# CIN tower with an MLP on one core: programs written out without loops, the third layer in eight pieces

## The diff under test

Each engine's program is written out for all 32 groups, with no loop and no register, and the semaphores' values are constants. The turns of the first layer on PE come after other slots (`P_SLOTS`); the slots in which DVE makes their products stay. The third layer of a quarter is cut into eight pieces of five matmuls, one after each of the chunks 15 to 22 of the next quarter's first group; one of the five chunk banks is held for its sum meanwhile, and the chunks turn through the other four. The four parts of the MLP's first layer follow after chunks 22 and 23, those of its second after 26 and 27, its output after 31; each takes its bank in the same turn as a chunk. h1 and z2 have buffers of their own instead of a part of `gram`. After the last group the order of work is about as before, on whatever banks come next. The table of the dense input is fetched by the queue of SP instead of ACT's.

```diff
@@ -83,24 +84,69 @@
 
 XA_SLOT = 1
 PAIR_SLOTS = [2, 7, 9, 12, 17, 19, 22]
-P_SLOTS = [6, 8, 12, 15, 20, 22, 25]
+P_SLOTS = [7, 12, 14, 17, 22, 24, 27]
 X1_SLOT_SCA, X1_SLOT_VEC, Z0_SLOT_VEC = 30, 34, 37
-MLP_TILE = 1
 
 SUM_AT = 4
 GRAM_AT = 4
 X0T_TILE = 3
 X0T_AT = TB * (M + 1)
 LOOKUPS = [2, 4, 4]
-FREE = 4
+
+
+Z2_SLOTS = [15, 16, 17, 18, 19, 20, 21, 22]
+H1_SLOTS = [22, 22, 23, 23]
+H2_SLOTS = [26, 27]
+OUT_SLOT = 31
+NH1, NH2 = H1 // 128, H2 // 128
+
+
+def top_after(g, s):
+
+    if g == 0 or g % QG:
+        return []
+    q = g // QG - 1
+    made = [("z2", q, 0)] if s == Z2_SLOTS[-1] else []
+    made += [("h1", q, o) for o in range(NH1) if s == H1_SLOTS[o]]
+    made += [("h2", q, o) for o in range(NH2) if s == H2_SLOTS[o]]
+    return made + ([("out", q, 0)] if s == OUT_SLOT else [])
+
+
+
+MADE = []
+for _g in range(NG):
+    for _s in range(NY):
+        MADE += [("y", _g, _s)] + top_after(_g, _s)
+MADE += [("z2", NQ - 1, 0)] + [("h1", NQ - 1, o) for o in range(NH1)]
+MADE += [("h2", NQ - 1, o) for o in range(NH2)] + [("out", NQ - 1, 0)]
+PLACE = {w: u for u, w in enumerate(MADE)}
+
+
+BANK, BEFORE = {}, {}
+_turn = collections.deque((b, None) for b in range(YB))
+for _w in MADE:
+    if _w[0] == "y" and _w[1] and _w[1] % QG == 0 and _w[2] == Z2_SLOTS[0] + 1:
+        _held = _turn.popleft()
+    if _w[0] == "z2":
+        BANK[_w], BEFORE[_w] = _held if _w[1] < NQ - 1 else _turn.popleft()
+    else:
+        BANK[_w], BEFORE[_w] = _turn.popleft()
+    _turn.append((BANK[_w], _w))
+
+
+def by_vec(what):
+    return what[0] == "y" and SLOTS[what[2]] == "V"
+
+
+
+TAKEN = {w: n + 1 for n, w in enumerate(w for w in MADE if by_vec(w))}
+TAKEN.update({w: n + 1 for n, w in enumerate(w for w in MADE if not by_vec(w))})
...
-        def all_pairs(engine, pair):
-            pair(0, 0)
-            with engine.Fori(0, QG // 2 - 1) as p:
-                pair(p * 2 + 2, p * 2 + 2)
-            with engine.Fori(0, NQ - 2) as q:
-                pair(q * QG + QG, 0, q)
-                with engine.Fori(0, QG // 2 - 1) as p:
-                    pair(q * QG + QG + p * 2 + 2, p * 2 + 2)
-            pair(NG - QG, 0, NQ - 2)
-            with engine.Fori(0, QG // 2 - 2) as p:
-                pair(NG - QG + p * 2 + 2, p * 2 + 2)
...
+        def bank_of(what):
+            return y_ps[BANK[what]]
+
+        def wait_taken(engine, what):
+            engine.wait_ge(taken_vec if by_vec(what) else taken_sca, TAKEN[what])
...
+                if g + 1 < NG:
+                    load_blocks(g + 1)
+                if g > 0 and g % QG == 0:
+                    wait_taken(sp, ("h1", g // QG - 1, NH1 - 1))
+                    sp.dma_start(dense_sb[:, :], dense_t[:, g // QG * QB:(g // QG + 1) * QB]
+                                 ).then_inc(dense_loaded, 16)
...
+            def wait_bank(what):
+                if BEFORE[what] is not None:
+                    wait_taken(pe, BEFORE[what])
...
+            def third_layer(q, part, parts):
+                if part == 0:
+                    wait_bank(("z2", q, 0))
+                    pe.wait_ge(gram_kept, (q + 1) * QG * NT)
+                zp = bank_of(("z2", q, 0))[:, 0:QB]
+                for m in range(M * part // parts, M * (part + 1) // parts):
+                    ins = nc.tensor.matmul(zp, k2_sb[:, m, :], gram[:, m, :], start=m == 0, stop=m == M - 1)
+                if part == parts - 1:
+                    ins.then_inc(made, 1)
+
+            def open_h1(q, o):
+                f, hp = slice(o * 128, (o + 1) * 128), bank_of(("h1", q, o))[:, 0:QB]
+                wait_bank(("h1", q, o))
+                pe.wait_ge(dense_loaded, q * 16 + 16)
+                nc.tensor.matmul(hp, w1_sb[:, 0, f], z0[:, q * QB:(q + 1) * QB], start=True, stop=False)
+                nc.tensor.matmul(hp, w1d_sb[:, f], dense_sb[:, :], start=False, stop=False)
+
+            def h1_of_z1(q, o):
+                nc.tensor.matmul(bank_of(("h1", q, o))[:, 0:QB], w1_sb[:, 1, o * 128:(o + 1) * 128], gram[:, M, :],
+                                 start=False, stop=False)
+
+            def close_h1(q, o):
+                wait_taken(pe, ("z2", q, 0))
+                nc.tensor.matmul(bank_of(("h1", q, o))[:, 0:QB], w1_sb[:, 2, o * 128:(o + 1) * 128], z2[:, :],
+                                 start=False, stop=True).then_inc(made, 1)
+
+            def h2_matmul(q, o, i):
+                ins = nc.tensor.matmul(bank_of(("h2", q, o))[:, 0:QB], w2_sb[:, i, o * 128:(o + 1) * 128], h1[:, i, :],
+                                       start=i == 0, stop=i == NH1 - 1)
+                if i == NH1 - 1:
+                    ins.then_inc(made, 1)
+
+            def make_out(q):
+                wait_bank(("out", q, 0))
+                for i in range(NH2):
+                    wait_taken(pe, ("h2", q, i))
+                    ins = nc.tensor.matmul(bank_of(("out", q, 0))[0:1, 0:QB], w3_sb[:, i:i + 1], h2[i],
+                                           start=i == 0, stop=i == NH2 - 1)
+                ins.then_inc(made, 1)
...
+            def group(g):
                 for s in range(NY):
                     j, c = divmod(s, NC)
-                    second_layer(g, e, s)
+                    second_layer(g, s)
                     if c == GRAM_AT:
-                        if more and j == X0T_TILE:
-                            pe.wait_ge(x_loaded, g * 16 + 32)
-                        if mlp is not None and j == MLP_TILE + 1:
-                            pe.wait_ge(y_out_ready, mlp + 1)
                         if j > 1:
-                            gram_of_tile(even, e, j - 2)
-                        elif after_first(g):
-                            gram_of_tile(even - 2 + 2 * e, 1 - e, j + 2)
-                        if more and j == X0T_TILE:
+                            gram_of_tile(g, j - 2)
+                        elif g > 0:
+                            gram_of_tile(g - 1, j + 2)
+                        if g + 1 < NG and j == X0T_TILE:
+                            pe.wait_ge(x_loaded, (g + 2) * 16)
                             transpose_x0()
-                    if mlp is not None and s == (MLP_TILE + 1) * NC - 1:
-                        third_layer(mlp)
-
-                        pe.wait_ge(y_used_vec, g * NV + sum(v <= s for v in VEC) + FREE)
-                        pe.wait_ge(y_used_sca, g * NS + sum(v <= s for v in SCA) + FREE)
-                        first_mlp_parts(mlp)
-                        rest_of_mlp(mlp)
-                    if more and s in P_SLOTS:
+                    if g + 1 < NG and s in P_SLOTS:
                         first_layer(g + 1, P_SLOTS.index(s))
-
...
+                    if g > 0 and g % QG == 0 and s in Z2_SLOTS:
+                        if g == QG and s == Z2_SLOTS[0]:
+                            pe.wait_ge(late_loaded, 7 * 16)
+                        third_layer(g // QG - 1, Z2_SLOTS.index(s), len(Z2_SLOTS))
+                    for kind, q, o in top_after(g, s):
+                        if kind == "h1":
+                            open_h1(q, o)
+                            h1_of_z1(q, o)
+                            close_h1(q, o)
+                        if kind == "h2":
+                            wait_bank((kind, q, o))
+                            wait_taken(pe, ("h1", q, NH1 - 1))
+                            for i in range(NH1):
+                                h2_matmul(q, o, i)
+                        if kind == "out":
+                            make_out(q)
...
-            all_pairs(pe, pair)
-            gram_of_tile(NG - 2, 1, 2)
-            pe.wait_ge(y_used_vec, NG * NV + FREE)
-            pe.wait_ge(y_used_sca, NG * NS + FREE)
-            first_mlp_parts(NQ - 1)
-            gram_of_tile(NG - 2, 1, 3)
-            third_layer(NQ - 1)
-            rest_of_mlp(NQ - 1)
+            for g in range(NG):
+                group(g)
+            gram_of_tile(NG - 1, 2)
+            for o in range(NH1):
+                open_h1(NQ - 1, o)
+            gram_of_tile(NG - 1, 3)
+            third_layer(NQ - 1, 0, 1)
+            for o in range(NH1):
+                h1_of_z1(NQ - 1, o)
+            for o in range(NH1):
+                close_h1(NQ - 1, o)
+            for i in range(NH1):
+                wait_taken(pe, ("h1", NQ - 1, i))
+                for o in range(NH2):
+                    if i == 0:
+                        wait_bank(("h2", NQ - 1, o))
+                    h2_matmul(NQ - 1, o, i)
+            make_out(NQ - 1)
...
+            def take_top(kind, q, o):
+                act.wait_ge(made, PLACE[kind, q, o] + 1)
+                ps = bank_of((kind, q, o))
+                if kind == "z2":
+                    nc.scalar.activation(z2[:, :], ps[:, 0:QB], ACT.Copy).then_inc(taken_sca, 1)
+                if kind == "h1":
+                    nc.scalar.activation(h1[:, o, :], ps[:, 0:QB], ACT.Relu, bias=b1_sb[:, o:o + 1]
+                                         ).then_inc(taken_sca, 1)
+                if kind == "h2":
```

(210 more changed lines are left out.)

156 lines of the change are left out of this document (47 added, 109 removed).

## What the kernel has to compute

```python
e = jnp.stack([tbl_0[ids[:, 0]], ..., tbl_39[ids[:, 39]]], axis=1)     # [B, M, D]
x = x0 = e
for k in (k0, k1, k2):                                                  # [128, h, M]
    x = jnp.einsum('bhd,bmd,ohm->bod', x, x0, k)
    outputs.append(jnp.sum(x, axis=-1))
z = jnp.concatenate(outputs, axis=1)                                    # [B, 384]
h = jnp.concatenate([z, dense_ctx], axis=1)                             # dense_ctx [., 16]
h = jnp.maximum(h @ W_top1 + b_top1, 0.0)                               # 512
h = jnp.maximum(h @ W_top2 + b_top2, 0.0)                               # 256
y = h @ W_top3
```

## Baseline

| | |
|---|---|
| time, median of 3 | 1425.34 us (1422.56 to 1426.18) |
| the profiled execution's own time, its span | 1424.52 us, 1422.7 us |
| PE busy | 1329.0 us (93%) |
| DVE, ACT, POOL busy | 987.4, 947.6, 981.0 us (69%, 67%, 69%) |
| chain that ended last | PE 70%, ACT 12%, issue 8%, DVE 6% |
| mean granted clock of TensorE | 0.987 |
| instruction queues q14 and q8 | 71 and 21 packets, 0.57 and 0.34 MB |

### One profiled run, no edit

How to read it: one execution, slowest core, us unless ns; L and a number is a source line. 1 busy time by engine, 2 the same in 40 slices (tenths; PEclk the granted TensorE clock), 3 DMA queues, 4 the chain that set the end, 5 groups by cost and what they waited for, 6 DMA issues and landing times.

```text
span 1422.7 us, 23869 instructions
## 1 busy us (share of the span) xinstructions
PE 1329.0 (93%) x5200; PEld 959.7 (67%) x5200; DVE 987.4 (69%) x2466; ACT 947.6 (67%) x3330; POOL 981.0 (69%) x871
## 2 busy tenths in 40 slices
PE   1899999999999999989899999999999999899999
PEld 0576767767777666667676776666777676666676
DVE  2578778787357776877626786777880877678780
ACT  1577777787267776767627786676771777677781
POOL 7687778777447777777635777687771777677560
PEclk9999999999999999999999999999999999999998
DMA  5522222222022221222202222122220222221000
GB/s 164 180 67 66 67 67 66 66 66 65 7 63 65 52 55 34 64 65 66 66 5 62 66 66 65 17 56 63 66 66 5 63 67 67 67 64 48 21 3 1
DMA packets 136590, 83.39 MB, mean 59 GB/s; under 512 B 98546, under 2 KB 103730, under 8 KB 136243
## 3 DMA queue, kind: packets, MB, share of 16 engines
q1 hardware_dynamic: 126162, 79.78, 19.4%
q0 software_dynamic: 10240, 2.64, 2.2%
q10 hardware_dynamic: 96, 0.05, 0.0%
HBM read 75.85 MB, written 3.94 MB: 56 GB/s over the span
## 4 chain that ended last, share of the span: by engine, by line
PE 70%; ACT 12%; issue 8%; DVE 6%; POOL 2%; DMA 1%; ACTq 1%; DVEq 0%; SPq 0%; POOLq 0%
PE y_ps L410 15%; PE y_ps L414 15%; PE y_ps L411 15%; PE x_ps L388 12%; ACT sums L551 9%; PE gram_ps L472 5%; DVE sums L649 4%; PE gram_ps L422 4%; POOL rows L326 2%; DVE pairs L627 2%; ACT xa_ps L529 1%; ACT gram L557 1%; PE gram_ps L395 1%; PE y_ps L466 1%; PE y_ps L465 1%
## 5 line engine op out<-in xcount | busy, mean ns | idle before, releaser
L551 ACT ACTIVATE sums<-y_ps,x0t 128x128 f32<-128x128 f32 x3072 | 867.6, 397 | 324.3 <-PE y_ps L414 298.7
L346 POOL TENSOR_TENSOR sums<-sums 128x512 f32<-128x512 f32 x512 | 661.3, 1292 | 341.5 <-ACT sums L551 328.9
L649 DVE SCALAR_TENSOR_TENSOR sums<-y_ps,x0t,sums 128x128 f32<-128x128 f32 x2048 | 576.5, 346 | 351.0 <-PE y_ps L414 323.5
L410 PE MATMUL y_ps<-k_hi,x_hi 128*128 128x512 f32 x1280 | 624.2, 488 | 18.5 <-ACT sums L551 18.0
L414 PE MATMUL y_ps<-k_hi,x_lo 128*128 128x512 f32 x1280 | 509.0, 398 | 0.0
L411 PE MATMUL y_ps<-k_lo,x_hi 128*128 128x512 f32 x1280 | 508.6, 397 | 0.0
L326 POOL DMA_INDIRECT rows<-in_tables,idx x320 | 311.4, 973 | 59.5 <-issue 29.8
L410 PEld LDWEIGHTS y_ps<-k_hi,x_hi 128*128 128x128 f32 x1280 | 242.3, 189 | 129.7 <-issue 51.3
L411 PEld LDWEIGHTS y_ps<-k_lo,x_hi 128*128 128x128 f32 x1280 | 243.2, 190 | 103.6 <-issue 53.5
L388 PE MATMUL x_ps<-pairs,w 120*128 120x512 f32 x448 | 239.2, 618 | 71.3 <-DVE pairs L627 71.1
L414 PEld LDWEIGHTS y_ps<-k_hi,x_lo 128*128 128x128 f32 x1280 | 242.1, 189 | 57.7 <-DVE x_lo L631 0.3
(11 more groups left out here) (34 smaller groups left out, 211.6 us busy)
## 6 DMA issues: line engine op xcount, KB each, us to landing
pairs<-x_rows SPq DMA_DIRECT2D x224, 240.0 KB
xa<-x_rows SPq DMA_DIRECT2D x32, 240.0 KB
rows<-in_tables,idx POOLq DMA_INDIRECT x320
blocks<-x0t SPq DMA_DIRECT2D x256, 10.0 KB
x_rows<-rows SPq DMA_DIRECT2D x192, 20.0 KB, 1.6
gram<-in_k_t SPq DMA_DIRECT2D x1, 2560.0 KB, 11.8
x<-x_rows SPq DMA_DIRECT2D x32, 80.0 KB
k_sb<-in_k_t SPq DMA_DIRECT2D x1, 2560.0 KB
```

Of the source, the lines that this page charges most:

```text
L346: nc.gpsimd.tensor_tensor(sums[:, p, 1], sums[:, p, 1], sums[:, p, place(s)], ALU.add).then_inc(terms_added, 1)
L410: nc.tensor.matmul(ps[:, :], x1_hi[:, e, n], k1_hi[:, k], start=True, stop=False)
L551: ins = nc.scalar.activation(weighted[:, o], y[:, o], ACT.Copy, scale=x0t[:, e, j, m:m + 1])
L649: ins = nc.vector.scalar_tensor_tensor(acc[:, o], y[:, o], x0t[:, e, j, m:m + 1], acc[:, o], ALU.mult, ALU.add)
```

## Measured

New time over old: 0.9465, so faster.

The changed kernel takes 1349.14 us (median; 1345.6 to 1352.62) against 1425.76 us of the kernel before in the same runs. The ratio is 0.9465, with a 95% interval from 0.9436 to 0.9495: faster by 76.6 us. The profiled execution has a span of 1346.8 us, 75.9 us less than before.

What follows compares the result with a forecast made beforehand. The prediction took PE to bound the kernel, busy 36.74 of 38.00 us in an ordinary group. Its terms summed as 1425.3 - 37.9 - 3 - 15 - 4 + 8 = 1373 us, range 1355 to 1396.

Steps and rivals of the forecast that it cites:

- smaller terms: Beside the two main causes: +8 us for the third layer in pieces, -3 us for the first group's late loads.
- The late turns: First-layer turns on PE in later slots: all 31 waits for their products go, -37.9 us.
- ACT's standstills: PE's waits for banks ACT had not freed, read as loop code fetched again: -15 us, and -4 us for slower clock.
- The third layer in pieces: Third layer cut up between chunks: hides nothing as PE is busy, adds changes of work and short waits, +8 us.
- The end: Stretch after PE's last transpose of x0: the forecast sum held no term for it, so 0 us.
- The first groups: Start of the kernel: the first group's late loads should give some 3 us more, -3 us.
- The strongest rival: Long programs fetched throughout, a 5.4 us PE stop every pair of groups, slower clocks, new bank waits: 1455 us; slower given 0.04.

## Looking back

### Why the prediction had the direction right and the size wrong

The main cause: PE had bounded the kernel before while idle about once a group, and two edits closed nearly all of those gaps. With the first-layer turns moved to later slots alone the kernel took 1382.9 us instead of 1425.8; with ACT's program alone written out without loops 1398.2 us; with both 1353.5 us. The whole change took 1349.1 us. The prediction was 1373 us, range 1355 to 1396. It named both causes and sized them at 57 us (37.9, 15 and 4), and with its smaller terms at 52 us in all, where the spans differ by 76 us. The steps that failed are the two sizes, taken from PE's listed waits, the second one above all, and the end, put at nothing.

**The late turns: -37.9 us forecast, -45.1 us measured.** The mechanism held: all waits for products past the start vanished and none appeared at the chunks. The size came from the listed idle time, 1.27 us a wait, while each group became 1.50 us shorter, thirty times (38.27 to 36.77 in the 27 ordinary ones; 68.8 to 67.3 in the three with the third layer, where it stays in one stretch). The rows of the kernel before show why:

```profile
425.24 0.40 PE L411 MATMUL y_ps<-k_lo,x_hi 128*128 128x512 f32 x1
425.47 0.40 PE L414 MATMUL y_ps<-k_hi,x_lo 128*128 128x512 f32 x1
427.14 1.13 PE L388 MATMUL x_ps<-pairs,w 120*128 120x512 f32 x2 [1.27 <-DVE pairs L627]
427.70 0.80 PE L410 MATMUL y_ps<-k_hi,x_hi 128*128 128x512 f32 x1
```

Matmuls listed at 0.40 us start 0.23 us apart. The idle time is counted from the listed end, 425.87 us, but the next could have started at 425.70: 1.44 us lost, not 1.27. The waiting pair then takes 0.56 us from its start to the next, against 0.46 without a wait. The Trainium skill, page "Perfetto Trace Analysis", section "Tensor Engine Instruction (MATMUL, LD_WEIGHTS)", says that TensorE's end time in a profile is estimated from the instruction's size and not observed. The trace agrees: starts 0.23 us apart under listed lengths of 0.40.

**ACT's standstills: -15 us and -4 us for the clock forecast, -31.4 us measured.** This was the largest miss, 12.4 of the 24 us. The prediction took the 18.0 us that PE was listed as waiting, supposed that some stops would stay, and guessed the clock's part; the loss is in the groups' lengths. Six groups were too long by 31.4 us together. The longest, 7.4 us, had one listed wait of 5.44 us. Its other 2 us are the hidden 0.2 us and the slower clock after it. Over the 30 us behind each of the six stops the granted clock was 0.94, 1.00, 0.89, 0.89, 0.94 and 0.94; the shortfalls add up to 12 us, an estimate of what the clock cost at most, where the prediction had 4. PE's timeline of the kernel before, and then a window (us, PE busy, PEld busy, DVE, ACT, POOL, granted clock, DMA share, GB/s):

```profile
1239.89 0.80 PE L410 MATMUL y_ps<-k_hi,x_hi 128*128 128x512 f32 x1 [5.44 <-ACT sums L551]
1240.49 0.63 PE L411 MATMUL y_ps<-k_lo,x_hi 128*128 128x512 f32 x1
1240.91 0.63 PE L414 MATMUL y_ps<-k_hi,x_lo 128*128 128x512 f32 x1
```

```profile
1240.00:1244.00 4.00, 4.00 (x9) 2.71 (x10) 3.60 (x10) 4.00 (x16) 1.35 (x2) 0.60 0.00 0
```

Starts are 0.42 to 0.43 us apart there, against 0.23 at full clock; the granted clock is 0.60 over these 4 us, between the levels of 1.2 and 2.4 GHz. That the stops come from ACT's loops, and not from fetching code as such, is shown: with ACT's program alone written out, its waits on "issue" fell from 20.9 to 0.8 us and five of the six long groups became plain. In the sixth DVE, still in a loop, stood still for 5.1 us, and in the fully written-out kernel no such stop is left. That kernel's instruction queues moved more (111 packets, 1.24 MB, against 92 and 0.91 MB), without a stop.

ACT's listed waits undercount the stops: at three of the six, 2.6 to 2.9 us of its standing still are put down to PE, whose chunk was there already (at one of them its last matmul started at 533.32 us, and ACT took it up at 536.90).

The places fit the loops. ACT's loops turn back eight times, at the start of the 5th, 7th, 13th, 15th, 17th, 21st, 23rd and 29th group; the six stops are at the last six of these and nowhere else. In the kernel before, instruction queue q14 moved 3 or 4 packets in the 12 us around each of these six starts (counted from 1 us after the transpose ahead), and none to two around every other from the second group on, with 1 and 0 at the two turns without a stop. With ACT's program alone written out it moved none to two at each of the six, and 51 packets in all against 71. This agrees with a loop's code being fetched again where ACT stops. That ACT waited for those packets is argued, not shown, and why the first two turns fetch less is open. The group's own loads do not tell the stops apart: over the same 12 us they ran at 148 to 153 GB/s at the six, and at 140 to 168 at the other starts, but for those behind a third layer and the last.

**The third layer in pieces: nothing hidden, right; +8 us forecast, +4.8 us measured, for another reason.** PE was busy 30.87 of 31.00 us there already, so filling DVE's and ACT's idle time could not help. In one stretch, with the late turns and ACT written out, such a group takes 67.3 us; in pieces 68.9, 1.6 us more for each of three. Putting the third layer of the changed kernel back in one piece, behind a later chunk, gave 67.1 us a group and 1346.2 us in time. The prediction charged thirty changes of work at 0.2 us and as much in waits for z2 and h1, which is 12 us and not the 8 it wrote. The traces show neither cost: the longer first matmul of a chunk behind a piece is made up by its earlier start, and PE does not wait for z2 or h1 in these groups. What they show is one wait a quarter, 1.66 us as listed and 1.82 us by the starts, for the last gram, because the first piece comes too early. So starting the third layer after chunk 15 is the part of the change that is best left out.

**The end: 0 forecast, -5.4 us measured.** The prediction put it at nothing, without a reason. Before, PE waited for all banks (0.8 us) ahead of the MLP's last run, and the granted clock was 0.50 from 1387 to 1395 us. The changed kernel takes each bank in turn, does not wait there, and stays at 1.00. With that wait alone put back in the changed kernel the stretch from PE's last transpose of x0 to the end grew from 68.8 to 74.5 us at a clock of 0.50. The wait is not the only trigger: with the third layer in one piece, and no such wait, the clock was 0.91 over twenty us of the end, and the end took 70.4 us. That clock fell behind a wait of 0.63 us for the last gram, and the changed kernel stayed at 1.00 behind one of 0.62, so part of these 5.4 us is luck; what decides is not known.

**The first groups: -3 us forecast, +1.1 us measured.** PE's waits for the first products shrank (3.62 and 0.60 us before, 1.94 after), but a wait of 2.7 us for the loads of the gram's blocks came ahead of the second transpose.

The sum of the terms as measured: -45.1 - 31.4 + 4.8 - 5.4 + 1.1 = -76.0 us. The strongest rival, written-out programs that stop at every fetch (1455 us), is refuted: past 70 us PE waits for nothing in the written-out kernel but the gram (1.66 us a quarter, 0.62 us at the end) and once 0.2 us in the last MLP run.

### What to carry to other kernels

Size a gap on the bounding engine by the distance between starts, or by the length of the same stage with and without it; the listed idle time left out 0.23 us of 1.50 here, and 13 of 31 us around the stops, where the clock fell too. A looped program that shows "issue" waits at the turn of its loop is worth writing out, first the engine that shows them, then looking again, since one engine's stop may cover another's. Where the bounding engine is busy throughout a stage, cutting its work in pieces gains nothing; if it is cut, the first piece must not come before what it reads is there, which cost 1.8 us a quarter here.

### What the runs showed of the hardware

- ACT stood still for up to 7.32 us where its loop turned back, at six of eight turns, each with 3 or 4 packets on q14 within 12 us; written out, it never did (0.8 us of "issue" waits in all).
- A single wait of 0.88 us on PE, ahead of small matmuls (16 and 128 rows by 256 columns), was followed by a granted clock of 0.50 and by 4.8 us of loss beyond the wait. The Trainium skill, page "TensorE: Matmul & The Clock Gate", section "Loop structure matters more than you think", says that back-to-back matmuls keep TensorE at its higher clock; this pair of traces agrees (1.00 without the wait, 0.74 over twenty us with it).
- The same wait need not have the same effect: behind 0.62 us for the last gram the changed kernel kept 1.00, and behind 0.63 us the kernel with the third layer in one piece had 0.55 for two us.
